# Two-layer graph network on one core: residuals, roundings and second biases at other places

**Trace summary.** One profiled execution on the slowest core, in us unless ns is written; L12 is line 12 of the kernel. 1 busy time (PEld: TensorE's weight loads), 2 busy tenths in 40 slices (PEclk: granted clock), 3 DMA queues, 4 the chain that ended last, 5 costly groups with the idle time before them and its releaser, 6 DMA issues.

```text
span 275.9 us, 4340 instructions
## 1 busy us (share of the span) xinstructions
PE 266.8 (97%) x1613; PEld 230.4 (84%) x1613; DVE 208.7 (76%) x393; ACT 130.8 (47%) x191; POOL 17.5 (6%) x30
## 2 busy tenths in 40 slices
PE   7999999999998999999999998999999999999995
PEld 6799988887674789897869988898898988989774
DVE  7999899669746789969478979966866668664174
ACT  5597556355423275486145834454534544332011
POOL 4100000000100109000030000000000000000010
PEclk9999999999999999999999999999999999999999
DMA  6895340401701239314301346974544640000002
GB/s 221 314 361 200 160 154 0 154 0 46 296 4 48 105 99 380 124 49 158 146 0 27 128 152 233 366 259 177 188 152 162 240 166 40 0 0 0 0 0 76
DMA packets 6798, 37.13 MB, mean 135 GB/s; under 512 B 1493, under 2 KB 1749, under 8 KB 2560
## 3 DMA queue, kind: packets, MB, share of 16 engines
q1 hardware_dynamic: 6640, 36.91, 36.2%
q10 hardware_dynamic: 144, 0.03, 0.1%
HBM read 36.42 MB, written 0.52 MB: 134 GB/s over the span
## 4 chain that ended last, share of the span: by engine, by line
PE 80%; DVE 12%; DMA 3%; issue 2%; ACT 1%; SPq 1%; POOL 0%; DVEq 0%; POOLq 0%
PE bank L385 18%; PE bank L386 17%; PE bank L387 17%; DVE w_lo L1079 5%; PE bank L453 5%; PE bank L392 3%; DMA raw<-stream 3%; PE bank L452 3%; PE bank L428 3%; PE bank L403 3%; PE bank L465 3%; PE bank L420 3%; PE bank L394 2%; DVE wide_lo L1071 1%; PE bank L648 1%
## 5 line engine op out<-in xcount | busy, mean ns | idle before, releaser
L1079 DVE TENSOR_TENSOR w_lo<-raw,w_hi 128x2048 fp32r<-128x2048 f32 x30 | 68.2, 2288 | 14.4 <-ACT w_hi L871 14.2
L871 ACT ACTIVATE w_hi<-raw 128x2048 fp32r<-128x2048 f32 x30 | 57.2, 1912 | 26.6 <-PE bank L387 20.6
L385 PE MATMUL bank<-xT_hi,w_hi 128*128 128x256 f32 x192 | 55.2, 287 | 0.8 <-DVE w_lo L1079 0.8
L387 PE MATMUL bank<-xT_hi,w_lo 128*128 128x256 f32 x192 | 54.2, 282 | 0.0
L386 PE MATMUL bank<-xT_lo,w_hi 128*128 128x256 f32 x192 | 54.2, 282 | 0.0
L385 PEld LDWEIGHTS bank<-xT_hi,w_hi 128*128 128x128 f32 x192 | 36.7, 191 | 1.9 <-issue 1.2
L386 PEld LDWEIGHTS bank<-xT_lo,w_hi 128*128 128x128 f32 x192 | 36.7, 191 | 0.3
L387 PEld LDWEIGHTS bank<-xT_hi,w_lo 128*128 128x128 f32 x192 | 36.7, 191 | 0.0
L964 ACT ACTIVATE fa<-bank,colsb 128x256 f32<-128x256 f32 x40 | 16.8, 472 | 33.7 <-PE bank L387 33.7
L385 PE MATMUL bank<-w_hi,wide_hi 128*128 128x512 f32 x80 | 32.6, 407 | 0.0
L387 PE MATMUL bank<-w_hi,wide_lo 128*128 128x512 f32 x80 | 31.6, 395 | 0.0
(11 more groups left out here) (313 smaller groups left out, 544.9 us busy)
## 6 DMA issues: line engine op xcount, KB each, us to landing
raw<-stream SPq DMA_DIRECT2D x33, 1024.0 KB, 4.9
xs<-x SPq DMA_DIRECT2D x2, 256.0 KB, 2.8
rows<-rows SPq DMA_DIRECT2D x1, 512.0 KB, 10.1
rows<-rows SPq DMA_DIRECT2D x1, 256.0 KB, 5.6
out<-xs SPq DMA_DIRECT2D x1, 256.0 KB, 2.1
out<-xs SPq DMA_DIRECT2D x2, 128.0 KB, 1.8
b2s<-b SPq DMA_DIRECT2D x1, 128.0 KB, 7.0
wf2s<-wf SPq DMA_DIRECT2D x1, 128.0 KB
```

The lines of the kernel that those rows point to most:

```text
L385: pe.matmul(o, a_hi, b_hi, start=first, stop=False)
L387: return pe.matmul(o, a_lo, b_hi, start=False, stop=last)
L871: act.activation(w_hi[i % SLOTS][:, :], raw[:, r % RAWS, :], ACT.Copy).then_inc(sem("hi_cut"), 1)
L1079: dve.tensor_tensor(w_lo[i % SLOTS][:, :], raw[:, raw_index(i) % RAWS, :], f32(w_hi[i % SLOTS][:, :]), ALU.subtract).then_inc(sem("raw_use ...
```

**Starting point.**

| | us |
|---|---|
| median of three runs (range) | 277.66 (277.44 to 278.0) |
| the profiled execution | 277.66 |
| its span, first to last instruction | 275.9 |
| TensorE busy | 266.8 |
| VectorE busy | 208.7 |
| ScalarE busy | 130.8 |
| GpSimd busy | 17.5 |

**Reference program.**

```python
edge_index = jnp.stack([src, dst])
xn = _layernorm(x, axis=-1)
x = x + _L0_gnn_ref(xn, edge_index, ...) + _L0_mix_ref(xn[None], ...)[0]
x = x + _L0_ffn_ref(_layernorm(x, axis=-1)[None], ...)[0]
xn = _layernorm(x, axis=-1)
x = x + _L1_gnn_ref(xn, edge_index, ...) + _L1_mix_ref(xn[None], ...)[0]
x = x + _L1_ffn_ref(_layernorm(x, axis=-1)[None], ...)[0]
```

**Patch.**

- Weight residuals: block 4 goes from ahead of the sum x1 to behind the first gate pick; block 10 from ahead of the key-value residuals to behind them (the y1 residuals move up too); block 13 from behind `spread_halves` to ahead of it. ScalarE's rounding of block 13 goes behind the router's affine steps, and h0's second residual on VectorE behind the statistics of x2's first tile.
- Second biases: `b2` and the gate shares are split into hi and lo rows (in `v_hi` and `v_lo`), rounded on ScalarE and VectorE; the bias is added by `mm3` instead of one float32 product. The copy `combT` goes.
- Layer 0's gate shares are turned between unit products, into banks 5 and 4.
- `turn("ln2", 0)` goes between the early and late products of DOWN0's second tile; the early products of GNN1's first tile go ahead of the shift products, and `turn("ln2", 1)` behind the late ones.
- Clock-keeping products at ln1: three behind the turn instead of seven ahead of it.
- ScalarE adds the key and query biases of the second half (banks 3 and 5).

```diff
@@ TensorE
             def last_down(tag, i, g):
                 weights_ready(pe, i)
-                pe.wait_ge(sem(b2_in), 16)
-                pe.wait_ge(sem("shared_in"), 16)
-                pe.wait_ge(sem(f"comb{tag[-1]}_T"), 1)
+                pe.wait_ge(sem("b2_1_lo"), 1)
+                pe.wait_ge(sem("shares1_lo"), 1)
+                pe.wait_ge(sem("shared_row"), 1)
                 def biases(tt):
-                    pe.matmul(bank[tt][:, :], combT[0:experts, tt * P:(tt + 1) * P], b2s[0:experts, :],
-                              start=False, stop=False)
+                    a = slice(tt * P, (tt + 1) * P)
+                    mm3(bank[tt][:, :], cT_hi[:, a], cT_lo[:, a], b2_hi[:, :], b2_lo[:, :], False, False)
...
             row_sum(bank[2], slice(UNIT_ROW, UNIT_ROW + 1))
-            keep_clock(7, 0, adj_hi[:, 0, :])
             turn("ln1", 0)
+            keep_clock(3, 0, adj_hi[:, 0, :])
             logits0(0)
...
+            def turn_shares(tt):
+                pe.wait_ge(sem("comb0"), tt + 1)
+                pe.transpose(bank[(5, 4)[tt]][0:E0, 0:P], comb[:, tt, 0:E0], ident[:, :])\
+                  .then_inc(sem("comb0_turned"), 1)
...
             early(bank[3][:, :], units[1], "a", False)
+            turn_shares(0)
             turn("h0", 0)
             after_low(bank[3][:, :], units[1], "a", "ln1_lo", 2).then_inc(sem("ffn0_up"), 1)
+            turn_shares(1)
             def expert_bias(tt):
-                pe.wait_ge(sem("comb0"), tt + 1)
-                if tt:
-                    pe.wait_ge(sem("comb0_T"), tt)
-                pe.transpose(bank[5][0:E0, 0:P], comb[:, tt, 0:E0], ident[:, :]).then_inc(sem("comb0_turned"), 1)
-                pe.wait_ge(sem("comb0_T"), tt + 1)
-                pe.matmul(bank[tt][:, :], combT[0:E0, tt * P:(tt + 1) * P], b2s[0:E0, :], start=True, stop=False)
+                a = slice(tt * P, (tt + 1) * P)
+                pe.wait_ge(sem("b2_0_lo"), 1)
+                pe.wait_ge(sem("shares0_lo"), tt + 1)
+                mm3(bank[tt][:, :], cT_hi[0:E0, a], cT_lo[0:E0, a], b2_hi[0:E0, :], b2_lo[0:E0, :], True, False)
...
-            grouped(bank[1][:, :], units[1], "a", "h0_lo", 2, False).then_inc(sem("ffn0_out"), 1)
+            early(bank[1][:, :], units[1], "a", False)
+            turn("ln2", 0)
+            after_low(bank[1][:, :], units[1], "a", "h0_lo", 2).then_inc(sem("ffn0_out"), 1)
             first = token_parts(xT_hi, xT_lo, GNN1, 0)
-            turn("ln2", 0)
+            pe.wait_ge(sem("ln2_hi"), nth("ln2_hi", 1))
+            early(bank[0][:, :], first, "a")
...
             ins.then_inc(sem("shift_done"), 1)
-            pe.wait_ge(sem("ln2_hi"), nth("ln2_hi", 1))
-            early(bank[0][:, :], first, "a")
+            after_low(bank[0][:, :], first, "a", "ln2_lo", 1).then_inc(sem("s_done"), 1)
             turn("ln2", 1)
-            after_low(bank[0][:, :], first, "a", "ln2_lo", 1).then_inc(sem("s_done"), 1)
...
-            pe.wait_ge(sem("q1_f"), nth("q1_f", 4))
+            pe.wait_ge(sem("q1_f"), nth("q1_f", 2))
+            pe.wait_ge(sem("q1_fs"), 2)
@@ ScalarE
                 if tt == 0:
+                    act.wait_ge(sem("o_done"), nth("o_done", 2))
+                    high("b2_0", b2_hi[0:E0, :], b2s[0:E0, :], "b2_0_in", 16)
                     high_block(6)
...
-                act.activation(combT[0:E0, tt * P:(tt + 1) * P], bank[5][0:E0, 0:P], ACT.Copy).then_inc(...)
+                high("shares0", cT_hi[0:E0, tt * P:(tt + 1) * P], bank[(5, 4)[tt]][0:E0, 0:P], "comb0_turned", tt + 1)
                 high_turned("h0", wide_hi, tt)
...
             for name, n, f, sq in (("k1", 0, fa, flat(xn)), ("q1", 1, fb, fa)):
+                act.wait_ge(sem(f"{name}_done"), nth(f"{name}_done", 2))
+                for m in range(2, 4):
+                    act.activation(f[:, m * T:(m + 1) * T], bank[3 + 2 * n][:, (m - 2) * T:(m - 1) * T], ACT.Identity,
+                                   bias=colsb[:, col + m:col + m + 1]).then_inc(sem(f"{name}_fs"), 1)
...
+            for tt in range(NT):
+                affine_high("ln4", COL_LN_G, COL_LN_B, tt)
             high_block(13)
-            for tt in range(NT):
-                affine_high("ln4", COL_LN_G, COL_LN_B, tt)
...
                 ffn1_step(n, None, FFN1 + n + SLOTS < BLOCKS)
+                if n == STEADY + (LAPS - 1) * BODY:
+                    high("shares1", cT_hi[0:E1, :], bank[4][0:E1, 0:T], "comb1_16", 1)
+                    high("b2_1", b2_hi[:, :], b2s[:, :], "b2_1_in", 16)
@@ VectorE
             low_block(3)
-            low_block(4)
...
                    .then_inc(sem(f"comb{n}_16"), 1)
-                if n:
-                    dve.memset(combT[E1:E1 + 1, :], SHARED_SCALE)
-                dve.tensor_copy(combT[0:64, :], b[0:64, 0:T]).then_inc(sem(f"comb{n}_T"), 1)
...
             gate_pick(0)
+            low("b2_0", b2_lo[0:E0, :], b2s[0:E0, :], b2_hi[0:E0, :])
+            low_block(4)
             low_ln1(1)
...
             gate_weight(1)
+            low_shares0(0)
             low_turned("h0", wide_lo, wide_hi, 0)
             gated_units(1)
+            low_shares0(1)
...
             low_block(5)
-            low_turned("h0", wide_lo, wide_hi, 1)
             for tt in range(NT):
...
                 stats("ln2", x_tiles[tt], tt, "x2", tt + 1)
-                if tt == 1:
+                if tt == 0:
+                    low_turned("h0", wide_lo, wide_hi, 1)
+                else:
                     low_turned("ln2", xT_lo, xT_hi, 0)
                 normalize("ln2", x_tiles[tt], tt, xn_tiles[tt])
...
-            low_block(10)
             low_scaled("qp", qf_lo[:, :], bank[3][:, :], qf_hi[:, :])
             for m in range(2):
                 low("kv1", xT_lo[:, a], bank[(6, 2)[m]][:, :], xT_hi[:, a], m + 1)
+            low_block(10)
+            for h in range(2):
+                low("y1", v_lo[:, a], bank[4 + h][:, :], v_hi[:, a], h + 1)
...
             hidden("ffn1", 1, False)
+            low_block(13)
             spread_halves(1, bank[4])
-            low_block(13)
...
+                if n == STEADY + (LAPS - 1) * BODY:
+                    low("shares1", cT_lo[0:E1, :], bank[4][0:E1, 0:T], cT_hi[0:E1, :])
+                    low("b2_1", b2_lo[:, :], b2s[:, :], b2_hi[:, :])
+                    dve.tensor_scalar(cT_hi[E1:E1 + 1, :], one, SHARED_SCALE, None, ALU.mult)
+                    dve.tensor_scalar(cT_lo[E1:E1 + 1, :], one, 0.0, None, ALU.mult).then_inc(sem("shared_row"), 1)
```

More of the change, by code:

```diff
@@ L119 @@
     "turned": NORMS, "hi": CUTS, "lo": CUTS,
-    "f": (("q", 1), ("k", 1), ("kv", 2), ("k1", 4), ("q1", 4), ("v1", 2)),
+    "f": (("q", 1), ("k", 1), ("kv", 2), ("k1", 2), ("q1", 2), ("v1", 2)),
     "done": (("fold", 4), ("q", 1), ("k", 1), ("v", 2), ("g_a", 1), ("kv", 1), ("g_b", 1), ("z", 2),
@@ L227, in gnn_kernel @@
         comb2 = xn[:, 1, 0:NT * P].rearrange("p (n e) -> p n e", n=NT)
-        combT = blockmask
+        b2_hi, b2_lo = v_hi[0:E1 + 1, 0:D], v_lo[0:E1 + 1, 0:D]
+        cT_hi, cT_lo = v_hi[0:E1 + 1, D:D + T], v_lo[0:E1 + 1, D:D + T]
         combT16 = iota[:, 0:T // 2].bitcast(F16)
@@ L835, in _ @@
                         down("ffn1", FFN1 + n, g, lap)
-            last_down("ffn1", BLOCKS - 1, GROUPS - 1, "b2_1_in", E1 + 1)
+            last_down("ffn1", BLOCKS - 1, GROUPS - 1)
             turn("ln5", 0)
@@ L980, in _ @@
             for name, n, f, sq in (("k1", 0, fa, flat(xn)), ("q1", 1, fb, fa)):
+                act.wait_ge(sem(f"{name}_done"), nth(f"{name}_done", 2))
+                col = (COL_BK, COL_BQ)[n]
+                for m in range(2, 4):
+                    act.activation(f[:, m * T:(m + 1) * T], bank[3 + 2 * n][:, (m - 2) * T:(m - 1) * T], ACT.Identity,
+                                   bias=colsb[:, col + m:col + m + 1]).then_inc(sem(f"{name}_fs"), 1)
                 for h in range(2):
                     a = slice(h * 512, (h + 1) * 512)
-                    high(name, wide_hi[:, n * 1024 + h * 512:n * 1024 + (h + 1) * 512], f[:, a], f"{name}_f",
-                         2 * h + 2)
+                    high(name, wide_hi[:, n * 1024 + h * 512:n * 1024 + (h + 1) * 512], f[:, a],
+                         (f"{name}_f", f"{name}_fs")[h], 2)
                     if n:
@@ L1011, in _ @@
                 high("y1", v_hi[:, h * 512:(h + 1) * 512], bank[4 + h][:, :], "y1_turned", h + 1)
-            high_block(13)
             for tt in range(NT):
                 affine_high("ln4", COL_LN_G, COL_LN_B, tt)
+            high_block(13)
             act.wait_ge(sem("r_done"), nth("r_done", 1))
@@ L1039, in _ @@
                 ffn1_step(n, None, FFN1 + n + SLOTS < BLOCKS)
+                if n == STEADY + (LAPS - 1) * BODY:
+                    high("shares1", cT_hi[0:E1, :], bank[4][0:E1, 0:T], "comb1_16", 1)
+                    act.wait_ge(sem("shared_in"), 16)
+                    high("b2_1", b2_hi[:, :], b2s[:, :], "b2_1_in", 16)
             for tt in range(NT):
```

(22 more changed lines are left out.)

5 lines of the change are left out of this document (1 added, 4 removed).

**Forecast.** TensorE, busy 97% of the span at full clock, was taken as the bound, so only its work and waits count. Terms -1.7-0.5+0.5-0.35-0.5-0.75-0.3 sum to -3.6, giving 274.0 us, range 272.9 to 275.8.

**Outcome.** The edit saved 1.3% of the run time.

The changed kernel takes 274.13 us (median; 273.70 to 274.36) beside 277.83 (277.44 to 278.06) of the kernel before on the same chip: a ratio of 0.9868, interval 0.9856 to 0.988. The forecast was 274.0 us, its range 272.9 to 275.8. The profiled execution took 274.19 us, with a span of 272.4.

The account below looks back on a forecast made before the run.

Parts of the forecast that it names:

- A: At ln1: residual 4 behind the first gate pick and three clock products behind the turn bring logits earlier, -1.7 us.
- B: Layer 0's second bias: early-turned gate shares and three split products replace turn, wait and float32 product, -0.5 us.
- C: End of layer 0: the new order brings waits at both ln2 tiles; +0.5 us, second bias's gain included.
- D: Layer 1: ScalarE adds half the key and query biases, so value products stop waiting for VectorE, -0.35 us.
- E: Layer 1: residual 10 behind the key-value residuals shortens TensorE's 0.63 us wait for them, -0.5 us.
- F: Ahead of the expert loop: residual 13 before share spreading, memset and copy dropped, starts the loop earlier, -0.75 us.
- G: Layer 1's second bias: three split products of 65 rows replace the float32 bias in both tiles, -0.3 us.
- (1): Rival, chance 0.12: no new wait at the end of layer 0, that step is -0.4; 273.1 us.
- (2): Rival, chance 0.10: layer-1 pauses return as another GpSimd add delays VectorE's key residuals; 275.1 us.
- (3): Rival, chance 0.08: at ln1, x1 waits for something other than the residual, gain only 0.3; 275.4 us.
- (4): Rival, chance 0.04: TensorE's clock falls with fewer clock products and new waits; an 8 us stretch would give 282.
- (5): Rival, chance 0.04: the change does little, A and F miss, C costs its upper end; 277.1 us.

Follow-up runs that it names:

- e_keep7: Changed kernel with seven clock products ahead of the turn of ln1's tile 0 and none behind; residual 4 stays as changed: 275.74 us.
- e_res4_back: Changed kernel with weight residual 4 again ahead of the sum x1, three clock products still behind the turn: 278.22 us median (275.70 to 278.61).
- e_bias0_undone: Changed kernel with layer 0's second bias as before: shares turned inside the bias step, float32 copy, one float32 product: 274.59 us.
- e_f32_early: Changed kernel with layer 0's shares still turned early, but copied in float32 and multiplied in one float32 product per tile: 273.97 us.
- e_ln2_order: Changed kernel with TensorE's old order at the end of layer 0 put back, VectorE's new order kept: 272.53 us.
- e_bias4_dve: Changed kernel with all four key and query bias steps on VectorE again: 274.63 us.
- e_res10_back: Changed kernel with weight residual 10 ahead of the key-value residuals again: 274.37 us.
- e_res13_back: Changed kernel with weight residual 13 behind the share spreading again, without the old memset and copy: 273.67 us.
- e_no_keep: Changed kernel without any clock products at ln1: 273.68 and 273.91 us at the full clock, 275.15 and 275.42 at 0.994.
- e_x2_behind: e_ln2_order with h0's second residual ahead of x2 again on VectorE: 272.57 us at full clock; one execution at 0.994 took 274.42.

**Why the prediction was right.**

The sum was right: -3.6 forecast, -3.70 in the medians, -3.87 from the mark; and no step is off by more than 0.2 us.

**A** (-1.7, measured 1.67). The sum starts 1.14 us behind the mark (67.67 from 66.53) where 67.3 from 66.15 was forecast, and the old 1.3 us from turn to logits stood. `e_keep7` and `e_res4_back` bear out that the two edits need each other. The latter shows one thing that the step's sentence on a late tile had wrong: it put what would be left at 0.1 to 0.3 us, which the one execution at the full clock bears out (275.70 us, 0.1 below 274.13+1.67), and overlooked the clock; most executions of that variant lost the whole of it and more.

**B** (-0.5, measured 0.49). The narrow products cost 0.88, as the 0.90 of the nearest rows had it. The size hangs on the wait, as `e_bias0_undone` and `e_f32_early` show.

**C** (+0.5, measured +0.35 with tile 1's gain of 0.70). This step went by a chain from T, which lay 1.02 behind the start of four late products (86.77, 87.79); these start at 85.00 now, so T is 86.02. x2 started at T+0.19 (0.26 forecast), the turn of tile 0 came at T+3.35 (3.5), that of tile 1 at T+8.54 (8.75), its products at T+9.82 (10.1), the keys at T+12.75 (12.95). Both waits were there, 0.42 (0.57) and 0.87 (0.85). `e_ln2_order` shows by itself that they are the loss: 1.35 us. What I had not drawn from it: with the rest of the change kept, the old order would beat the new one by all of that, since the key products' weight residual had moved forward too.

**D** (-0.35, measured 0.51): mis-sized, and its bound of 0.35 was too tight. I took the bracket, 0.36, for the whole loss. In `e_bias4_dve` the bracket is 0.38, yet the distance from the row ahead is 113.95-113.06=0.89, and without the wait 0.36 (113.58 from 113.22): 0.53 lost. The bracket leaves out what the start behind a wait costs. The wait on VectorE that stood against the step, put at 0.2 us, is 0.88 (the row at 106.22 below), and costs TensorE nothing here.

**E** (-0.5, measured 0.52), borne out by `e_res10_back`. Of the 0.63 in the bracket, about 0.12 us of wait is left, as the prediction's signs had it ("0.1 before the key-value ones' successor"): TensorE still starts right behind the second key-value residual, which now comes earlier.

**F** (-0.75, measured 0.62): the sum has the mechanism right and is a little mis-sized. "162.40+2.25+1.32=165.97" lets the loop wait for residual and spreading alike, so that their order does not matter and only "memset and copy go" counts. The traces bear that out. What the step names first, the order, brings nothing beside the dropped copy, and my expectation for `e_res13_back`, by which the order alone was worth 0.75 us, was at odds with the sum. What the sum had wrong is its last link. It took the 0.12 us between the residual's end and the loop to stand behind the spreading too, and there it is 0.34. TensorE's wait for the spreading stands ahead of the loop, that for the residual inside it, so the loop entry may be the difference; no run shows it by itself.

**G** (-0.3, measured 0.32): 0.69 us for three products of 65 rows, as forecast. It rests on the two traces alone; no variant undid it. The same goes for the moves of the y1 residuals and of block 13's rounding, whose share is not shown.

**The rivals.** (1) is out: both waits of C are there. (2) is out in its effect, not in its cause. GpSimd's additions and VectorE's two key residuals in the changed kernel:

```profile
105.60 3.06 POOL L358 TENSOR_TENSOR base<-base,rows 128x512 f32<-128x512 f32 x2
```

```profile
106.22 3.00 DVE L1088 TENSOR_TENSOR wide_lo<-fa,wide_hi 128x512 fp32r<-128x512 f32 x2 [0.88 <-ACT wide_hi L887]
...
112.40 0.87 DVE L1390 TENSOR_SCALAR fb<-bank,colsb 128x256 f32<-128x256 f32 x2
```

The pair is still stretched beside GpSimd, 3.00 us where two such residuals elsewhere take 1.29, as the lock that the Trainium skill states (SBUF — State Buffer, SBUF: two separate sides) would have it. But VectorE's share of the query biases ends at 113.27, ahead of TensorE's 113.58, so nothing waits. (3) is out by A's 1.67. (4), the fallen clock, didn't come in the changed kernel, and came in three of its neighbours, at 1.5 to about 3 us: its chance of 0.04 was for a danger that was one edit away. In `e_res4_back` it follows a wait of 1.40 us; in `e_no_keep` it came with a wait of 0.69, which `e_keep7` has too without a fall, so the wait alone does not decide it. The Trainium skill (TensorE: Matmul & The Clock Gate, HAM oscillation — how this bites in real kernels) warns of pauses; `e_res4_back` agrees, and the other two have the same pause and differ in the clock. (5) is out.

**What to carry to other kernels.**

Count gains as distances between starts from a mark that the change doesn't touch, with and without the wait: a bracket can be 0.15 short of the loss (D), and a wait that has lost its bracket need not be gone (E, F). A turn needs independent products between itself and those that read its copy; moving work ahead of it that was its cover costs what was covered, here 1.35 us. Before crediting an edit, ask which of the two things that end near each other the waiting engine really waits for: the one whose end keeps the same distance from its start in every variant (F). Unread products inside a wait that is there anyway cost nothing, and here the clock held far more often with them than without.

**What was not expected of the hardware.**

- Waits of 0.69 us before the logits leave the full clock alone with seven 512-column products ahead of the turn (`e_keep7`), but with none there the clock fell in two of four executions of `e_no_keep`. With the three products behind the turn it fell, at a place not known, in one of four executions of `e_x2_behind`. The same program on the same chip came out at 0.988, 0.994 and 1.0 in `e_res4_back`. Why one execution differs from the next is open.
- In `e_res4_back` the fall shows first in the rows behind the turn (1.50 us instead of 0.94 for three clock products, 1.71 instead of 1.06 for the logits), and the two windows from 72 to 80 us have a mean of 0.56 and 0.59: about seven of the eight microseconds at the lower level.
- A float32 product of 512 columns with 8 rows takes TensorE 1.05 us, three split products of 8 rows 0.88, three of 65 rows 0.69: fewer rows were not cheaper here. The neighbours differ, so how much of this is the change between shapes is open.
- The start of a program of identical code varies by up to 0.76 us between profiled executions (the mark at 65.88 to 66.64), as much as whole steps of this change.
